# Macaron block on eight cores: rounding by conversion to int32 in place of the added constant

## The chip, the cores and the metric

One Trainium2 chip. The program runs on all eight cores, each with its own batch element and its own copy of the weights, with no exchange between them. The time is the device time in microseconds of the slowest core.

## The reference

Each of the 8 sequences of 4096 tokens (1024 wide, f32) goes through FFN, attention, FFN, with a residual around each. Cut to what matters here:

```python
def _weight_quant(w):
    scale = 1.0 / jnp.clip(jnp.mean(jnp.abs(w)), 1e-05)
    return jnp.clip(jnp.round(w * scale), -1.0, 1.0) / scale
def _act_quant(x):
    scale = 127.0 / jnp.clip(jnp.max(jnp.abs(x), axis=-1, keepdims=True), 1e-05)
    return jnp.clip(jnp.round(x * scale), -128.0, 127.0) / scale
def _bitlinear(x, w):
    return jnp.einsum('bsi,oi->bso', _act_quant(x), _weight_quant(w))
def ffn(x):                                   # w_gate, w_up 4096x1024, w_down 1024x4096
    return _bitlinear(silu(_bitlinear(x, w_gate)) * _bitlinear(x, w_up), w_down)
x = x + 0.5 * ffn(layernorm(x))
x = x + attn(layernorm(x))                    # projections, cumulative sums along the tokens
x = x + 0.5 * ffn(layernorm(x))
```

So every activation and every weight of the FFN is rounded to a whole number, half to even; the matmuls then run on whole numbers in bf16.

## The kernel before

A core works through its 4096 tokens in 8 chunks of T = 512, each of TT = 4 token tiles of 128. A chunk is: FFN 1, attention, FFN 2. There are 16 FFNs in all. PE does the matmuls and all transposes, DVE and ACT evict PSUM, GpSimd and SyncE issue DMAs, and semaphores (cV, cS, cT, cG count the finished operations of DVE, ACT, PE, GpSimd) order everything by hand: `cV.wait(TE)` is a wait of PE for all that DVE has been given so far. Each engine works in program order; a DMA that is issued from ACT's queue goes out when ACT gets to it.

**Rounding.** MAGIC is 1.5 x 2^23. A value to which it is added in f32 is left rounded to a whole number in the low bits. Before a transpose ACT writes x * A + B with MAGIC contained in the bias (L480 for the input of an FFN, L605 for the hidden activations, 4096 wide), PE transposes the f32 values into PSUM (L382, L385), and the eviction subtracts MAGIC and writes bf16: on DVE at L395, on ACT at L403.

**transpose_quads** takes up to four quads here. A quad is eight 128x128 transposes into two PSUM banks (1024 columns), evicted by one instruction; quads 0 and 2 by DVE, 1 and 3 by ACT. `savedV`, `savedS` hold the counts for which PE waits before it writes a pair of banks; without the argument `saved` they are taken from cV.n and cS.n when the function is called.

**An FFN** is emit_ffn_pre (statistics on DVE, L480 on ACT, four quads into aq), then emit_ffn_rest: gate and up matmuls for 8 blocks of 512 columns (L564, L569), weights loaded from ACT's queue by gu_load (L511, L513), evicted by silu on ACT (L531) and product and maximum on DVE (L534, L540); then the four L605 on ACT, one per token tile, and behind them one call of transpose_quads per tile (16 quads into hq); then, if it is given, pre_next (emit_ffn_pre of the next chunk, in 7 of the 16 FFNs); then the down projection, whose weights come through dn_load from ACT's queue (L627) to L646.

**The ternary stream** runs once, at the start (emit_tern_stream). For each of the three weights SyncE loads 16 pieces of 128x2048 f32 for the mean of the absolute value (ACT, L221), and then 16 pieces again to be rounded: tern_piece has DVE scale and add MAGIC (L275), subtract it and take the minimum with 1 (L278), take the maximum with -1 and write bf16 (L284), and GpSimd writes the piece to DRAM (L289). There are four input buffers `tpc`, two of them in the region that attention uses as OAR. Chunk 0's gate and up loads wait for the DMAs of the gate and up pieces (dTG, dTU).

**Attention** transposes with evac="copy" (L393, L401), and copies three columns on DVE (L752 to L754) ahead of the projections (L716).

## Time and profile before

| | us |
|---|---|
| median of 2 timed runs | 6535.3 |
| lowest, highest | 6461.62, 6608.97 |
| the profiled execution | 6457.37 |
| its span on the slowest core, core 2 | 6456.3 |
| spans of all cores | 6358.7 to 6456.3 |
| mean granted clock of TensorE, by core | 0.806 to 0.818 |

| engine | busy us | share |
|---|---|---|
| PE | 3955.0 | 61% |
| PE weight load | 2069.5 | 32% |
| DVE | 2275.2 | 35% |
| ACT | 1309.7 | 20% |
| POOL | 479.5 | 7% |

The profile is one execution, read on its slowest core; core 2 here. Busy shares are means over stages with different limits. All cores do the same work. The profiled execution's time, 6457.37, is what the durations of the rows belong to; the median is that of two other executions.

### The profile page before, as it was taken

Reading aid. Unit: us, or ns where it says so; the run is one execution under the profiler, and the core shown is the slowest. Engines: PE = TensorE matmul, PEld = TensorE weight load, DVE = VectorE, ACT = ScalarE, POOL = GpSimd, SP = SyncE. Lnnn points to the kernel's source line nnn. Section 1 sums busy time; section 2 is a strip of 40 time slices with the busy share of each in tenths; the row PEclk is TensorE's granted clock in tenths of the full one; section 3 lists DMA queues with packets and bytes.
Section 4 is the critical chain, followed back from the end, with each engine's and each line's share of the span. In section 5 each row is a group of like instructions: output and inputs, shape, how many; then the busy total and the mean of one; then the engine's idle time right before and its main releaser. Section 6 shows DMA issues by size and latency. Waiting matters only on the chain.

```text
span 6456.3 us, 52991 instructions; the slowest of 8 cores (6358.7 to 6456.3 us)
## 1 busy us (share of the span) xinstructions
PE 3955.0 (61%) x19026; PEld 2069.5 (32%) x19026; DVE 2275.2 (35%) x3475; ACT 1309.7 (20%) x1600; POOL 479.5 (7%) x505
## 2 busy tenths in 40 slices
PE   0008738775468647686377745686476863687557
PEld 0004414343233323344143432333233441333323
DVE  3443163222532244231642235322532316412352
ACT  2112112122121221221121221212112211202211
POOL 0000020001100020000200021000200012000200
PEclk6559858797789878898699977898698986899679
DMA  7993522335224343235224352243432362242522
GB/s 227 291 301 97 114 51 92 124 95 101 65 72 157 82 82 105 71 119 119 51 92 138 97 87 84 72 150 87 68 107 97 97 122 51 79 133 91 94 82 97
DMA packets 229199, 699.74 MB, mean 108 GB/s; under 512 B 22096, under 2 KB 22096, under 8 KB 224848
## 3 DMA queue, kind: packets, MB, share of 16 engines
q10 hardware_dynamic: 110592, 402.70, 19.7%
q0 software_dynamic: 76576, 159.41, 13.8%
q1 hardware_dynamic: 41776, 134.24, 6.6%
q8 instruction: 159, 2.61, 0.2%
q14 instruction: 96, 0.79, 0.0%
HBM read 788.55 MB, written 41.94 MB: 129 GB/s over the span
## 4 chain that ended last, share of the span: by engine, by line
PE 46%; DVE 20%; DMA 17%; ACT 10%; issue 6%; POOL 1%; DVEq 0%; ACTq 0%; SPq 0%; POOLq 0%
PE PB L564 11%; PE PB L569 11%; PE PB L646 9%; DMA sarena<-sc_d 8%; PE PB L382 7%; PE PB L716 5%; DVE pool L534 3%; DMA sarena<-sc_u 3%; ACT pool L605 2%; DMA pool<-wgt 2%; DMA pool<-wdt 2%; ACT pool L732 1%; DMA pool<-wut 1%; ACT pool L531 1%; DVE smal L540 1%
## 5 line engine op out<-in xcount | busy, mean ns | idle before, releaser
L564 PE MATMUL PB<-sarena,poolb 128*128 128x512 bf16 x4096 | 1589.0, 388 | 319.0 <-DMA sarena<-sc_u 119.9
L569 PE MATMUL PB<-sarena,poolb 128*128 128x512 bf16 x4096 | 1586.9, 387 | 0.0
L646 PE MATMUL PB<-sarena,poolb 128*128 128x512 bf16 x4096 | 963.0, 395 | 179.7 <-DMA sarena<-sc_d 179.2
L382 PE MATMUL PB<-ident,pool 128*128 128x128 f32 x2464 | 441.7, 339 | 853.8 <-ACT pool L480 359.9
L534 DVE SCALAR_TENSOR_TENSOR pool<-PB,smal,pool 128x512 f32<-128x512 f32 x512 | 381.9, 746 | 1327.6 <-ACT pool L531 1326.9
L564 PEld LDWEIGHTS PB<-sarena,poolb 128*128 128x128 bf16 x4096 | 406.1, 99 | 887.6 <-issue 447.4
L382 PEld LDWEIGHTS PB<-ident,pool 128*128 128x128 f32 x2464 | 385.6, 181 | 882.4 <-issue 882.4
L646 PEld LDWEIGHTS PB<-sarena,poolb 128*128 128x128 bf16 x4096 | 400.1, 100 | 738.4 <-issue 350.8
L531 ACT ACTIVATE pool<-PB,smal 128x512 f32<-128x512 f32 x512 | 326.8, 684 | 1435.2 <-PE PB L569 1389.6
L569 PEld LDWEIGHTS PB<-sarena,poolb 128*128 128x128 bf16 x4096 | 406.2, 99 | 480.0 <-issue 39.7
L716 PE MATMUL PB<-poolb 128*128 128x256 bf16 x3072 | 408.4, 301 | 156.8 <-ACT pool L732 125.0
L659 DVE SCALAR_TENSOR_TENSOR xsb<-PB,smal,xsb 128x512 f32<-128x512 f32 x64 | 43.6, 744 | 1137.1 <-PE PB L646 1137.1
L716 PEld LDWEIGHTS PB<-poolb 128*128 128x128 bf16 x3072 | 325.1, 107 | 240.1 <-issue 171.4
L540 DVE TENSOR_REDUCE smal<-pool 128x1 f32<-128x512 f32 x512 | 351.2, 686 | 54.3 <-DVE pool L534 1.9
L992 PE MATMUL PB<-poolb 128*128 128x512 bf16 x512 | 203.7, 576 | 262.3 <-DMA poolb<-wpt 150.5
L395 DVE TENSOR_SCALAR poolb<-PB 128x1024 bf16<-128x1024 f32 x160 | 196.0, 1225 | 472.7 <-PE PB L385 472.7
L696 POOL DMA_DIRECT2D poolb<-wk1t x64 | 45.8, 720 | 4142.6 <-PE PB L646 4054.3
L605 ACT ACTIVATE pool<-pool,smal 128x4096 f32<-128x4096 f32 x64 | 238.0, 3789 | 61.5 <-DVE smal L589 57.3
L979 PE MATMUL PB<-bprow,onesrb 1*128 1x512 bf16 x64 | 29.8, 616 | 354.0 <-DVE poolb L903 354.0
L403 ACT ACTIVATE poolb<-PB,smal 128x1024 bf16<-128x1024 f32 x160 | 176.0, 1109 | 250.3 <-PE PB L385 250.3
L230 PE MATMUL PB<-smal,onesc 128*1 128x1 f32 x6 | 0.6, 164 | 340.8 <-DVE smal L227 340.8
L732 ACT ACTIVATE pool<-PB,bsb 128x256 f32<-128x256 f32 x384 | 145.2, 489 | 281.6 <-PE PB L716 281.4
(132 smaller groups left out, 2591.4 us busy)
## 6 DMA issues: line engine op xcount, KB each, us to landing
sarena<-sc_g ACTq DMA_DIRECT2D x256, 512.0 KB, 4.2
sarena<-sc_u ACTq DMA_DIRECT2D x256, 512.0 KB, 5.3
sarena<-sc_d ACTq DMA_DIRECT2D x256, 512.0 KB, 3.8
pool<-wgt SPq DMA_DIRECT2D x32, 1024.0 KB, 11.4
pool<-wut SPq DMA_DIRECT2D x32, 1024.0 KB, 11.9
pool<-wdt SPq DMA_DIRECT2D x32, 1024.0 KB, 13.2
poolb<-wk1t POOLq DMA_DIRECT2D x64, 512.0 KB, 9.0
poolb<-wq1t POOLq DMA_DIRECT2D x64, 512.0 KB, 7.5
```

The source lines that it names most:

```text
L382: TE.transpose(out=PB[:, b * 1024 + j * 128: b * 1024 + (j + 1) * 128], in_=s_, identity=ident[:, :])
L395: cV.inc(V.tensor_scalar(out=dst, in0=pt, scalar1=MAGIC, scalar2=None, op0=ALU.subtract))
L531: cS.inc(S.activation(out=sl, in_=pb[ttg * 4 + (tt % 2)][:, :], func=AF.Silu, scale=cg[:, tt:tt + 1]))
L534: cV.inc(V.scalar_tensor_tensor(out=hbuf[:, tt, ob_ * 512:(ob_ + 1) * 512], in0=pb[ttg * 4 + 2 + (tt % 2)][:, :], scalar=cu[:, tt:tt + 1], ...
L540: cV.inc(V.reduce_max(out=hpart[:, tt * 8 + ob_:tt * 8 + ob_ + 1], in_=hbuf[:, tt, ob_ * 512:(ob_ + 1) * 512], axis=AXX, apply_absolute_va ...
L564: TE.matmul(out=pb[ttg * 4 + (tt % 2)][:, :], lhsT=aq[:, tt, ic, :], rhs=gsl[:, bsel * 2048 + ic4 * 512: bsel * 2048 + (ic4 + 1) * 512], s ...
L569: tl_ = TE.matmul(out=pb[ttg * 4 + 2 + (tt % 2)][:, :], lhsT=aq[:, tt, ic, :], rhs=usl[:, bsel * 2048 + ic4 * 512: bsel * 2048 + (ic4 + 1) ...
L605: cS.inc(S.activation(out=hbuf[:, tt, :], in_=hbuf[:, tt, :], func=AF.Identity, scale=s2v[:, tt:tt + 1], bias=magic_ap))
L646: tl_ = TE.matmul(out=pb[tt * 2 + obk][:, :], lhsT=hq[:, tt, ic, :], rhs=dsl[:, bsel * 2048 + ic2 * 1024 + obk * 512: bsel * 2048 + ic2 * ...
L716: tl_ = TE.matmul(out=pb[et][:, 0:HT], lhsT=aw_tile(dc, et), rhs=xn2T[:, dc, rhs_off + th * HT: rhs_off + th * HT + HT], start=(dc == 0), ...
L732: sl2 = S.activation(out=out_fm[:, et, out_off + th * HT: out_off + th * HT + HT], in_=pb[eh * 4 + ei][:, 0:HT], func=func, bias=bias_ap[: ...
L992: tl_ = TE.matmul(out=pb[th * 4 + (tt % 2) * 2 + eb][:, :], lhsT=OB_[:, dc, tt * 128:(tt + 1) * 128], rhs=aw_tile(dc, 0)[:, 0:0 + 512] if ...
```

## The change

The constant MAGIC goes. Scaled values go through the transposes unrounded, and the rounding is done by writing to an int32 tile and converting back. Two columns serve this: dcol is added before the conversion and nm128_ap after it. At the start a small sequence on DVE converts 1.5 and sets them by the result: 128.5 and -128 if the conversion truncates, 0 and 0 if it rounds. The instructions are the same either way.

- transpose_quads with evac="submagic": the eviction is two instructions instead of one, on DVE (PSUM to int32 qiV, qiV to bf16) and on ACT (PSUM to int32 qiS, qiS to bf16), with a wait of the engine for its own operations before each. The count that frees the banks within a call is taken after the first.
- tern_piece: four DVE operations instead of three: scale and minimum with 1.4375, maximum with -1.4375, add dcol into int32 (qiT), add nm128_ap into bf16. The input buffer is given back after the third.
- Two of the four input buffers tpc move to the region of KB, which is part of hbuf, as qiV, qiS and qiT take the place they had. ACT's first gate and up loads of chunk 0 therefore wait for DVE's last operation of the stream as well (tern_done["v"]).
- L605 loses its bias operand, and the two Bq operations their second constant.
- In attention DVE waits for ACT's copies ahead of its three small copies.

```diff
@@ -101,6 +102,10 @@
     bsb = E(nc.sbuf_tensor("bsb", [128, 3 * DC], F32))
     smal = E(nc.sbuf_tensor("smal", [128, 288], F32))
     mean1 = E(nc.sbuf_tensor("mean1", [1, 8], F32))
+    qi32 = pool.bitcast(I32)
+    qiV = qi32[:, 16392:17416]
+    qiS = qi32[:, 17416:18440]
+    qiT = qi32[:, 18440:20488]
     stats = smal[:, 0:48]
     mv = smal[:, 48:56]
     rstd = smal[:, 56:60]
@@ -127,11 +132,12 @@
     qc = smal[:, 168:176]
     xnc = smal[:, 176:184]
     preS = [smal[:, 192:224], smal[:, 224:256]]
-    magic_ap = smal[:, 184:185]
+    c128_ap = smal[:, 184:185]
     cmb = smal[:, 188:191]
     epsln_ap = smal[:, 185:186]
     epskc_ap = smal[:, 186:187]
-    nmagic_ap = smal[:, 187:188]
+    nm128_ap = smal[:, 187:188]
+    dcol = smal[:, 143:144]
     PB = E(nc.psum_tensor("PB", [128, 4096], F32))
     pb = [PB[:, k * 512:(k + 1) * 512] for k in range(8)]
 
@@ -170,10 +176,21 @@
     V.memset(oarc, 0.0)
     V.memset(qc, 0.0)
     V.memset(xnc, 0.0)
-    V.memset(magic_ap, MAGIC)
+    V.memset(c128_ap, 128.0)
     V.memset(epsln_ap, EPS_LN)
     V.memset(epskc_ap, EPS_KC)
-    cV.inc(V.memset(nmagic_ap, -MAGIC))
+    cV.inc(V.memset(dcol, 1.5))
+    cV.wait(V)
+    cV.inc(V.tensor_copy(out=qi32[:, 16392:16393], in_=dcol))
+    cV.wait(V)
+    cV.inc(V.tensor_scalar(out=t1[:, 0:1], in0=qi32[:, 16392:16393],
+                           scalar1=-2.0, scalar2=-1.0,
+                           op0=ALU.add, op1=ALU.mult))
+    cV.wait(V)
+    V.tensor_scalar(out=dcol, in0=t1[:, 0:1], scalar1=128.5, scalar2=None,
+                    op0=ALU.mult)
+    cV.inc(V.tensor_scalar(out=nm128_ap, in0=t1[:, 0:1], scalar1=-128.0,
+                           scalar2=None, op0=ALU.mult))
     dB.inc(SY.dma_start(out=bsb[:, 0:DC],
                         in_=bq1.ap().rearrange("(j p) -> p j", p=128),
                         allow_slow_non_contiguous=True), 16)
@@ -197,7 +214,7 @@
 
     ttr = smal[:, 191:192]
     tpc = [tpiece[:, 0:2048], tpiece[:, 2048:4096],
-           pool[:, 16392:18440], pool[:, 18440:20488]]
+           pool[:, 4096:6144], pool[:, 6144:8192]]
     tst = [poolb[:, 12296:14344], poolb[:, 14344:16392],
            poolb[:, 8200:10248], poolb[:, 10248:12296]]
     tw_state = {"idx": 0, "slotV": [None] * 4, "stgV": [None] * 4}
@@ -272,18 +289,22 @@
         sbf = tst[bsel][:, 0:pf]
         dTI[bsel].wait(V)
         cV.wait(V)
-        cV.inc(V.tensor_scalar(out=buf, in0=buf, scalar1=sw_slot, scalar2=MAGIC,
-                               op0=ALU.mult, op1=ALU.add))
-        cV.wait(V)
-        cV.inc(V.tensor_scalar(out=buf, in0=buf, scalar1=MAGIC, scalar2=1.0,
-                               op0=ALU.subtract, op1=ALU.min))
+        cV.inc(V.tensor_scalar(out=buf, in0=buf, scalar1=sw_slot, scalar2=1.4375,
+                               op0=ALU.mult, op1=ALU.min))
+        cV.wait(V)
+        cV.inc(V.tensor_scalar(out=buf, in0=buf, scalar1=-1.4375,
+                               scalar2=None, op0=ALU.max))
+        cV.wait(V)
+        ti = qiT[:, 0:pf]
+        cV.inc(V.tensor_scalar(out=ti, in0=buf, scalar1=dcol, scalar2=None,
+                               op0=ALU.add))
+        tw_state["slotV"][bsel] = (cV, cV.n)
         cV.wait(V)
         prev = tw_state["stgV"][bsel]
         if prev is not None:
             prev[0].wait(V, prev[1])
-        cV.inc(V.tensor_scalar(out=sbf, in0=buf, scalar1=-1.0, scalar2=None,
-                               op0=ALU.max))
-        tw_state["slotV"][bsel] = (cV, cV.n)
+        cV.inc(V.tensor_scalar(out=sbf, in0=ti, scalar1=nm128_ap, scalar2=None,
+                               op0=ALU.add))
         cV.wait(G)
         osem = osems[bsel]
         osem.inc(G.dma_start(out=dst_ap, in_=sbf), 16)
@@ -367,8 +388,8 @@
         cV.wait(V)
         cV.inc(V.tensor_tensor(out=Bq, in0=mv[:, 0:8:2], in1=Aq, op=ALU.mult))
         cV.wait(V)
-        cV.inc(V.tensor_scalar(out=Bq, in0=Bq, scalar1=-1.0, scalar2=MAGIC,
-                               op0=ALU.mult, op1=ALU.add))
+        cV.inc(V.tensor_scalar(out=Bq, in0=Bq, scalar1=-1.0, scalar2=None,
+                               op0=ALU.mult))
 
     def transpose_quads(quads, evac="copy", eng="alt", saved=None):
         v0, s0 = saved if saved is not None else (cV.n, cS.n)
@@ -387,21 +408,35 @@
                        b * 1024 + len(srcs) * 128],
                 in_=srcs[-1], identity=ident[:, :]))
             pt = PB[:, b * 1024:b * 1024 + len(srcs) * 128]
+            w_ = len(srcs) * 128
             if eng == "V" or (eng == "alt" and qi % 2 == 0):
                 cT.wait(V)
                 if evac == "copy":
                     cV.inc(V.tensor_copy(out=dst, in_=pt))
+                    savedV[b] = cV.n
                 else:
-                    cV.inc(V.tensor_scalar(out=dst, in0=pt, scalar1=MAGIC,
-                                           scalar2=None, op0=ALU.subtract))
-                savedV[b] = cV.n
+                    cV.wait(V)
+                    cV.inc(V.tensor_scalar(out=qiV[:, 0:w_], in0=pt,
+                                           scalar1=dcol, scalar2=None,
+                                           op0=ALU.add))
+                    savedV[b] = cV.n
+                    cV.wait(V)
+                    cV.inc(V.tensor_scalar(out=dst, in0=qiV[:, 0:w_],
+                                           scalar1=nm128_ap, scalar2=None,
+                                           op0=ALU.add))
             else:
                 cT.wait(S)
                 if evac == "copy":
                     cS.inc(S.copy(out=dst, in_=pt))
+                    savedS[b] = cS.n
                 else:
-                    cS.inc(S.add(out=dst, in_=pt, add=nmagic_ap))
-                savedS[b] = cS.n
+                    cS.wait(S)
+                    cS.inc(S.activation(out=qiS[:, 0:w_], in_=pt,
+                                        func=AF.Identity, bias=dcol))
+                    savedS[b] = cS.n
+                    cS.wait(S)
+                    cS.inc(S.add(out=dst, in_=qiS[:, 0:w_],
+                                 add=nm128_ap))
 
     def xstage(tt):
         hs, ti = tt // 2, tt % 2
@@ -472,8 +507,8 @@
         cV.inc(V.tensor_tensor(out=pBq, in0=pmv[:, 0:8:2], in1=pAq,
                                op=ALU.mult))
         cV.wait(V)
-        cV.inc(V.tensor_scalar(out=pBq, in0=pBq, scalar1=-1.0, scalar2=MAGIC,
-                               op0=ALU.mult, op1=ALU.add))
+        cV.inc(V.tensor_scalar(out=pBq, in0=pBq, scalar1=-1.0, scalar2=None,
+                               op0=ALU.mult))
         cV.wait(S)
         sl_ = None
         for tt in range(TT):
@@ -515,6 +550,8 @@
 
         if c == 0:
             for s_, n_ in tern_done["gu"]:
+                s_.wait(S, n_)
+            for s_, n_ in tern_done["v"]:
                 s_.wait(S, n_)
         gu_load(0)
         gu_load(1)
@@ -603,8 +640,8 @@
                                    scalar1=127.0, scalar2=None, op0=ALU.mult))
             cV.wait(S)
             cS.inc(S.activation(out=hbuf[:, tt, :], in_=hbuf[:, tt, :],
-                                func=AF.Identity, scale=s2v[:, tt:tt + 1],
-                                bias=magic_ap))
+                                func=AF.Identity,
+                                scale=s2v[:, tt:tt + 1]))
             p1_cS.append(cS.n)
         for tt in range(TT):
             TE.wait_ge(cS.h, p1_cS[tt])
@@ -748,6 +785,7 @@
                   VT[:, :, tt * 128:(tt + 1) * 128])
                  for tt in (tt0, tt0 + 1)])
             if th == 0:
+                cS.wait(V)
                 cV.wait(V)
                 V.tensor_copy(out=xn2T[:, :, 0], in_=xnc)
                 V.tensor_copy(out=QB[:, :, 0], in_=qc)
@@ -1071,6 +1109,7 @@
     emit_ffn_pre(0, xsb[0], True, 0)
     emit_tern_stream()
     tern_done["gu"] = [(x, x.n) for x in dTG + dTU]
+    tern_done["v"] = [(cV, cV.n)]
     tern_done["d"] = [(x, x.n) for x in dTD]
     tern_done["ti"] = [(x, x.n) for x in dTI]
 
```

## Rows read from the trace of the kernel before

**Rows 1.** The page: its head, and the chain that ended last by engine.

```profile
span 6456.3 us, 52991 instructions; the slowest of 8 cores (6358.7 to 6456.3 us)
...
PE 46%; DVE 20%; DMA 17%; ACT 10%; issue 6%; POOL 1%; DVEq 0%; ACTq 0%; SPq 0%; POOLq 0%
```

**Rows 2.** Instruction groups by shape: busy us, mean ns of one | idle before.

```profile
L605 ACT ACTIVATE pool<-pool,smal 128x4096 f32<-128x4096 f32 x64 | 238.0, 3789 | 61.5 <-DVE smal L589 57.3 <-DVE smal L592 4.2
...
L395 DVE TENSOR_SCALAR poolb<-PB 128x1024 bf16<-128x1024 f32 x160 | 196.0, 1225 | 472.7 <-PE PB L385 472.7
L403 ACT ACTIVATE poolb<-PB,smal 128x1024 bf16<-128x1024 f32 x160 | 176.0, 1109 | 250.3 <-PE PB L385 250.3
...
L480 ACT ACTIVATE pool<-xsb,smal 128x1024 f32<-128x1024 f32 x64 | 74.1, 1228 | 42.9 <-DVE smal L475 42.9
...
L278 DVE TENSOR_SCALAR pool<-pool 128x2048 f32<-128x2048 f32 x48 | 58.9, 1227 | 5.1
...
L898 DVE SCALAR_TENSOR_TENSOR pool<-pool 128x512 f32<-128x512 f32 x32 | 22.1, 692 | 3.8 <-DVE smal L895 0.5
...
L824 ACT ACTIVATE pool<-pool 128x512 f32<-128x512 f32 x32 | 20.2, 630 | 3.2 <-ACT pool L821 0.4
```

**Rows 3.** Timeline of PE: start, length in us, instructions [idle before <-releaser].

```profile
1388.21 1.73 PE L382 MATMUL PB<-ident,pool 128*128 128x128 f32 x7 [6.76 <-ACT poolb L403]
...
1396.06 0.95 PE L382 MATMUL PB<-ident,pool 128*128 128x128 f32 x7 [1.36 <-ACT poolb L403]
...
1401.10 0.96 PE L382 MATMUL PB<-ident,pool 128*128 128x128 f32 x7 [1.35 <-ACT poolb L403]
...
1410.53 5.75 PE L646 MATMUL PB<-sarena,poolb 128*128 128x512 bf16 x17 [5.75 <-DMA sarena<-sc_d]
...
1515.64 8.84 PE L716 MATMUL PB<-poolb 128*128 128x256 bf16 x64 [3.27 <-ACT pool L732]
...
1555.18 7.18 PE L716 MATMUL PB<-poolb 128*128 128x256 bf16 x64 [1.57 <-ACT pool L401]
1565.62 4.64 PE L716 MATMUL PB<-poolb 128*128 128x256 bf16 x21 [3.27 <-ACT pool L732]
...
2888.98 1.73 PE L382 MATMUL PB<-ident,pool 128*128 128x128 f32 x7 [6.22 <-ACT poolb L403]
...
2895.69 0.96 PE L382 MATMUL PB<-ident,pool 128*128 128x128 f32 x7 [1.36 <-ACT poolb L403]
```

**Rows 4.** Timeline of ACT and its DMA queue (ACTq), the FFN from 1366.

```profile
1385.98 2.09 ACT L403 ACTIVATE poolb<-PB,smal 128x1024 bf16<-128x1024 f32 x2
1391.96 1.11 ACT L403 ACTIVATE poolb<-PB,smal 128x1024 bf16<-128x1024 f32 x1 [3.89 <-PE PB L385]
1394.80 1.11 ACT L403 ACTIVATE poolb<-PB,smal 128x1024 bf16<-128x1024 f32 x1 [1.73 <-PE PB L385]
...
1404.95 0.81 ACTq L627 DMA_DIRECT2D sarena<-sc_d  x2
```

**Rows 5.** Timelines of PE, DVE and ACT's queue, another FFN, from 1882.

```profile
1882.91 0.95 PE L382 MATMUL PB<-ident,pool 128*128 128x128 f32 x7 [1.36 <-ACT poolb L403]
...
1911.71 1.72 PE L382 MATMUL PB<-ident,pool 128*128 128x128 f32 x7 [25.12 <-ACT pool L480]
...
1887.16 0.70 DVE L327 BATCH_NORM_STATS2 smal<-xsb 128x6 f32<-128x512 f32 x1
...
1917.75 0.81 ACTq L627 DMA_DIRECT2D sarena<-sc_d  x2
```

**Rows 6.** Stretches: us; busy PE PEld DVE ACT POOL; PEclk, DMA share, GB/s.

```profile
103.80:190.60 86.80, 0.00 (x0) 0.00 (x0) 59.86 (x48) 0.00 (x0) 10.98 (x15) 0.50 1.02 280
...
1565.60:1569.00 3.40, 3.38 (x17) 2.41 (x18) 0.00 (x0) 0.00 (x0) 0.00 (x0) 0.50 1.11 200
```

**Rows 7.** Timeline of PE: first matmul of chunk 0's FFN and a later one.

```profile
480.42 0.58 PE L564 MATMUL PB<-sarena,poolb 128*128 128x512 bf16 x1 [89.17 <-DVE smal L497]
...
1727.70 0.59 PE L564 MATMUL PB<-sarena,poolb 128*128 128x512 bf16 x1 [7.88 <-DMA sarena<-sc_u]
```

More of the change, by code:

```diff
@@ L8 @@
 F32 = mybir.dt.float32
+I32 = mybir.dt.int32
 BF16 = mybir.dt.bfloat16
```

## The prediction

> **What bounds the kernel now.** I read the page first. The span is 6456.3 us on the slowest core, and the chain that ended last is 46% PE, 20% DVE, 17% DMA and 10% ACT [rows 1]. No single engine sets the end, so a change is worth what it does to the stage in which it stands. The costs of one instruction come from the groups of instructions [rows 2]. What a stage waits for comes from the timelines of the stages that the diff touches: the quantised transposes inside an FFN (PE in [rows 3], ACT in [rows 4]), those ahead of an FFN [rows 5], and the ternary stream at the start ([rows 6, 7]).
>
> The reader is to see two things there. One: within the FFN the 16 quads of transposes go in four calls of transpose_quads, one for each token tile, and every call but the first starts with counters taken at that moment, so PE waits for *all* evictions of the call before. With PE warm a call starts at 1396.06 and the next at 1401.10 [rows 3], a period of 5.04 us: four quads at some 0.9 us (seven of the eight transposes of one take 0.95), then ACT's eviction of the last, 1.11. Two: the last eviction of ACT is in front of the weight loads for the next matmuls in ACT's own queue (issue at 1404.95 [rows 4]), and PE then stands still until they land (start 1410.53, idle 5.75 [rows 3]). Nothing runs beside an eviction that could hide more of it.
>
> **The change, part by part.** Durations are those of one profiled execution of 6457.4 us. It agrees with the lower of the two timed runs (6461.62) and lies 1.2% under their median of 6535.3, whose other run is 6608.97. The sum is made against 6457.
>
> *The second pass.* Each of the 160 DVE and 160 ACT evictions (128x1024, 1.225 and 1.109 us [rows 2]) becomes two: PSUM to int32 in SBUF, then int32 to bf16. Pass one has the shape and the source of today's eviction, so I keep its duration. For pass two the trace has no int32 row. ACT, from SBUF: L480, 1024 wide with two pointer operands, takes 1.228, L605, 4096 wide, 3.789, so a column costs 2.561/3072 = 0.83 ns; L824, 512 wide with no pointer, takes 0.630, so 1024 wide 1.06, and each pointer 0.085. With one pointer, the bias, pass two costs 1.14 to 1.15. I take 1.15, with 1.06 and 1.23 as bounds. DVE: L278 moves 2048 f32 elements from SBUF to SBUF in 1.227, exactly what L395 needs for 1024 from PSUM, so SBUF to SBUF runs at twice the rate, and 1024 elements then cost what 512 cost at the single rate, 0.69 (L898) [rows 2]. If int32 loses that, it costs 1.23. I take 0.69, as the f32 row is the nearest. A wait on the engine's own last instruction costs 0.1 us on either engine (3.2 us of idle before 32 L824, 5.1 before 48 L278).
>
> The Trainium skill, "Vector Engine (DVE) Microarchitecture Reference", section 5.1, asks for one source and a destination in SBUF for that double rate and names no dtype; by it the sum is the one below, and by one that excluded int32 it would be the rival at 6757.
>
> *One call, PE warm.* Quad 1 is written 2.0 us after the call starts; ACT: pass one to 3.14, pass two 3.24 to 4.39, then quad 3: pass one 4.49 to 5.60, pass two 5.70 to 6.85, PE again at about 7.0. Against 5.04 that is +1.95. DVE ends at 2.4 + 0.1 + 0.69, then 3.3 to 4.52 and 5.3, under ACT's 6.85 even at 1.23 a pass (6.3), so DVE's second pass is covered by ACT's in this place.
>
> *First call.* ACT runs its four L605 first; its two evictions begin only at 1385.98 (2.09 for both), and PE goes on at 1388.21 [rows 3, 4]. After: two pairs of 1.11 + 1.15 with four gaps of 0.1 make 4.9, so +2.8; L605 loses its pointer bias, 0.085 each, which makes up for a tenth or two of this; I keep 2.8.
>
> *Second call, PE cold.* Quad 1 is evicted from 3.75 us after the start (1391.96), quad 3 from 6.6 (1394.80) [rows 4]; the period is 7.85 here and 6.71 in the FFN at 2888.98 [rows 3]; I take 7.1. After: pass one 3.75 to 4.86, pass two to 6.1, quad 3 pass one to 7.3, pass two to 8.53, PE at 8.7. +1.7.
>
> *Third and fourth call.* +1.95 for the third. The fourth ends with the load issue, which goes out behind the start of ACT's last pass two: 5.77 after the call's start instead of 3.85, +1.9. Where a pre_next follows (7 of 16 FFNs), the next step is DVE's statistics instead, 4.25 us after the start (1882.91 to L327 at 1887.16 [rows 5]); they start at 5.4, +1.15. Sum: 2.8 + 1.7 + 1.95 + 1.9 = 8.35 us for 9 FFNs and 7.6 for 7: 75 + 53 = 128 us.
>
> *PE's clock.* PE stands still about 1.35 us between calls now and goes on at its high level (2.4 GHz: seven transposes in 0.95 us, against 1.73 at the low one, 1.2 GHz) [rows 3]. After, it stands 2.4 us ahead of the third call and 3.2 ahead of the fourth. L716's 64 matmuls take 7.18 us behind a pause of 1.57, 8.84 behind one of 3.27, and behind another of 3.27 21 of them take 4.64 at a granted clock of 0.50 [rows 3, 6]. So pauses of this length do bring the low level, the shorter one less surely. A low call has the period of the cold one, 8.7 instead of 7.0, so +1.7; I take it for half of the two calls: 1.7 x 16 = 27 us (bounds 0 and 55).
>
> *Quads ahead of an FFN.* The same four, cold: PE at 1911.71, load issue at 1917.75, 6.04 after; then 3.75 + 1.11 + 0.1 + 1.15 + 0.1 + 1.11 + 0.1 = 7.4 to 7.5. +1.5 for 15 of them, 23 us. Chunk 0's own only moves the first weight load, +1.
>
> *Ternary stream.* 48 pieces go from three DVE operations (1.23 each from SBUF to SBUF [rows 2]) to four. DVE is busy 59.9 of the 86.8 us of such a stage now, 1.25 for each of 48, with the DMA share at 1.02 [rows 6]: DMA sets it. Four at 1.25 with 0.1 to 0.15 of gap each are 5.5 a piece, 16 x 5.5 = 88 us, just over that. Both limits close together cost more than the larger: +5 a stage, 15 us. If int32 runs at the single rate two of the four take 2.3, so 7.6 a piece, 122 us a stage, +35.
>
> *The new wait.* ACT holds gu_load of chunk 0 until DVE has ended the stream. PE starts right behind DVE's last small operation today, at 480.42 (idle until DVE's L497) [rows 7], as the loads landed long before; before other FFNs PE waits 7.88 us for the same loads [rows 7]. +7 once. Behind that wait in ACT's queue is nothing else that could run.
>
> *cS.wait(V) in attention.* Three small DVE copies now follow ACT's last copy: 0.1 to 0.5 us for 8, +3. The few set-up operations on DVE run while x is being loaded.
>
> Sum: 128 + 27 + 23 + 1 + 15 + 7 + 3 = 204, so 6457 + 204 = 6661, and I say 6660 (+3.1%).
>
> **Rivals.** *The second passes are hidden* (the other side). PSUM is free after pass one, and ACT's work in a warm call is 2 x 2.46 = 4.9, under the period of 5.04; if PE started the next call on the pass-one counts, the calls would keep their period. It decides where PE's wait counts pass one only. Against it: saved=None takes cV.n and cS.n after both passes. It would leave 2.7 us an FFN (43), and 23 + 1 + 15 + 7 + 3: 92, or 6550, under 2%.
> *int32 at the single rate on DVE.* +30 for each of three stages beyond my 5, and 1.0 for 7 statistics: 97 more, 6757. For it: no row shows otherwise. Against: the f32 rows and the address pattern, which stays the same.
> *The low clock always.* +27 and a few us more, 6690.
> *The high clock always.* 6634.
>
> **How the numbers follow.** My own case with the clock as reckoned or high 0.60 (6610 to 6690); clock low or stages lengthened further 0.17 (6690 to 6740); int32 slow on DVE 0.15 (6720 to 6790); hidden 0.06; something that takes over 200 us away 0.02. About 2% is what a measurement of this kernel can tell from no change, so 6586 is the border: slower 0.92, same 0.07, faster 0.01. The range reaches from 6590, which a cheaper ACT pass (1.06), a high clock and a stream without loss would come near, to 6780, which holds the slow int32.
>
> **What would show it.** Right: L403's line splits into two ACT groups of 160, about 1.11 and 1.15; warm calls 7.0 us apart; the issue of the down-projection's loads 5.8 after the fourth call's start; PE idle ahead of L382 up by some 100 us; DVE operations of 128x1024 from int32 at 0.69. Wrong: calls still 5.04 apart, an int32 pass of 1.2 us on DVE or far from 1.15 on ACT, or a stage of the stream over 100 us.

## The result, and the profile after

| | before | after |
|---|---|---|
| median, us | 6494.37 (10 runs) | 6668.23 (11 runs) |
| lowest to highest | 6422.15 to 6608.97 | 6653.55 to 6799.38 |
| span of the profiled execution, slowest core | 6456.3 | 6667.4 |

The changed kernel takes 1.0338 of the time before, with a 95% interval of 1.0303 to 1.0373. In some executions of either kernel the cores of one die stand at a lower clock and the time is longer; the medians contain them, the ratio doesn't, so it isn't 6668.23 / 6494.37. It is slower, as predicted: +3.4% where +3.1% was forecast against a base of 6457, and the 6660 us of the prediction lie 8 under the median. The page of the changed kernel, its head and its chain by engine:

```profile
span 6667.4 us, 53783 instructions; the slowest of 8 cores (6569.9 to 6667.4 us)
...
PE 41%; DVE 23%; DMA 15%; ACT 12%; issue 7%; POOL 1%; DVEq 1%; ACTq 0%; SPq 0%; POOLq 0%
```

Against [rows 1] the span is 211 us longer, PE's share of the chain falls from 46% to 41%, and those of ACT and DVE rise by 2 and 3 points. Line numbers moved: L382 is now L403, L646 is L683, L605 is L642, L716 is L753. The instruction groups by shape of the changed kernel (busy us, mean ns of one | idle before):

```profile
L642 ACT ACTIVATE pool<-pool,smal 128x4096 f32<-128x4096 f32 x64 | 232.1, 3697 | 61.8 <-DVE smal L626 61.8
...
L419 DVE TENSOR_SCALAR pool<-PB,smal 128x1024 int32<-128x1024 f32 x160 | 205.5, 1284 | 491.5 <-PE PB L406 489.9 <-DVE poolb L424 0.2
...
L438 ACT ACTIVATE poolb<-pool,smal 128x1024 bf16<-128x1024 int32 x160 | 183.6, 1148 | 15.4 <-ACT pool L434 0.7
...
L434 ACT ACTIVATE pool<-PB,smal 128x1024 int32<-128x1024 f32 x160 | 178.2, 1114 | 243.8 <-PE PB L406 236.3
...
L424 DVE TENSOR_SCALAR poolb<-pool,smal 128x1024 bf16<-128x1024 int32 x160 | 120.5, 753 | 17.6 <-DVE pool L419 0.5
...
L306 DVE TENSOR_SCALAR poolb<-pool,smal 128x2048 bf16<-128x2048 int32 x48 | 61.8, 1287 | 8.6 <-DVE pool L299 8.1
...
L299 DVE TENSOR_SCALAR pool<-pool,smal 128x2048 int32<-128x2048 f32 x48 | 61.7, 1286 | 5.5 <-DVE pool L295 0.5
```

The one group of 160 on ACT [rows 2] is two: 1.114 and 1.148 us. On DVE the int32 pass takes 0.753, not 1.23. L642 without its bias takes 3.697 instead of 3.789.

**Inside an FFN.** PE in the changed kernel, core 0 (start, length, instructions [idle before]), then ACT and its queue in the same stretch:

```profile
1410.28 1.73 PE L403 MATMUL PB<-ident,pool 128*128 128x128 f32 x7 [8.94 <-ACT poolb L438]
...
1419.30 0.95 PE L403 MATMUL PB<-ident,pool 128*128 128x128 f32 x7 [3.39 <-ACT poolb L438]
...
1426.34 0.96 PE L403 MATMUL PB<-ident,pool 128*128 128x128 f32 x7 [3.35 <-ACT poolb L438]
...
1436.88 3.62 PE L683 MATMUL PB<-sarena,poolb 128*128 128x512 bf16 x8 [6.86 <-DMA sarena<-sc_d]
```

```profile
1405.33 1.11 ACT L434 ACTIVATE pool<-PB,smal 128x1024 int32<-128x1024 f32 x1
1406.54 1.15 ACT L438 ACTIVATE poolb<-pool,smal 128x1024 bf16<-128x1024 int32 x1
1407.78 1.11 ACT L434 ACTIVATE pool<-PB,smal 128x1024 int32<-128x1024 f32 x1
1408.98 1.15 ACT L438 ACTIVATE poolb<-pool,smal 128x1024 bf16<-128x1024 int32 x1
...
1428.43 1.12 ACT L434 ACTIVATE pool<-PB,smal 128x1024 int32<-128x1024 f32 x1 [2.23 <-PE PB L406]
1429.64 1.15 ACT L438 ACTIVATE poolb<-pool,smal 128x1024 bf16<-128x1024 int32 x1
1430.88 1.11 ACT L434 ACTIVATE pool<-PB,smal 128x1024 int32<-128x1024 f32 x1
1432.08 1.15 ACT L438 ACTIVATE poolb<-pool,smal 128x1024 bf16<-128x1024 int32 x1
1432.15 0.81 ACTq L664 DMA_DIRECT2D sarena<-sc_d  x2
```

This is [rows 3, 4] again with every step longer. The second call starts at 1410.28, when ACT has done four passes instead of two behind its last L642. The third call starts 7.04 us before the fourth (1419.30, 1426.34), where it was 5.04. The loads for the down projection are issued at 1432.15, behind the start of ACT's last pass and 5.81 us after the fourth call's start; PE waits for them until 1436.88. Over the whole kernel the wait of L382 for ACT's eviction, 154.3 us before, is 100 us longer, as the prediction had named among its signs. The row of PE's waits after (us, times, longest):

```profile
PE PB L403 <- ACT poolb L438: 254.4, 48, 10.4
```

**By stage.** The table is worked out from the timelines of all eight cores, as means over the cores; "call n" is the time from the start of call n of transpose_quads to that of the next. n is how often the stage occurs. The last column is n times the difference.

| stage | n | before | after | sum, us |
|---|---|---|---|---|
| start to the first gate matmul | 1 | 467.9 | 487.6 | +19.7 |
| call 1 | 16 | 12.85 | 15.47 | +41.9 |
| call 2 | 16 | 7.06 | 8.79 | +27.7 |
| call 3 | 16 | 5.05 | 8.12 | +49.0 |
| call 4 to the down projection, no pre_next | 9 | 8.66 | 11.13 | +22.2 |
| call 4 to the first transposes of pre_next | 7 | 28.31 | 30.32 | +14.1 |
| those transposes to the down projection | 7 | 10.83 | 12.25 | +9.9 |
| transposes ahead of FFN 2 to its gate matmul | 8 | 13.49 | 15.25 | +14.1 |
| attention | 8 | 234.04 | 235.44 | +11.2 |
| all other stages | | | | -7 |

They add up to the +203 us by which the mean of the eight spans went from 6419.0 to 6621.6. Each column is one profiled execution, and unchanged stages differ between executions: the 16 down projections, which only v2 touches, sum to between 1033 and 1045 us in the other kernels here.

### The profile page after: what moved, and what is told of

Read it like the earlier page. It is cut to its first block, busy times and chain, and to the rows that moved or that the text cites. A ratio compares the mean times of both kernels' runs of the same rounds, so it can differ in the third digit from the quotient of the medians.

```text
span 6667.4 us, 53783 instructions; the slowest of 8 cores (6569.9 to 6667.4 us)
## 1 busy us (share of the span) xinstructions
PE 3962.1 (59%) x18745; PEld 2113.3 (32%) x19026; DVE 2470.1 (37%) x3687; ACT 1489.9 (22%) x1760; POOL 488.6 (7%) x505
## 4 chain that ended last, share of the span: by engine, by line
PE 41%; DVE 23%; DMA 15%; ACT 12%; issue 7%; POOL 1%; DVEq 1%; ACTq 0%; SPq 0%; POOLq 0%
PE PB L606 11%; PE PB L601 10%; PE PB L683 8%; DMA sarena<-sc_d 8%; PE PB L753 5%; PE PB L403 5%; DMA sarena<-sc_u 3%; DVE pool L571 3%; ACT pool L434 2%; ACT pool L642 2%; ACT poolb L438 2%; DVE smal L577 1%; ACT pool L769 1%; ACT pool L568 1%; ACT pool L515 1%
## 5 line engine op out<-in xcount | busy, mean ns | idle before, releaser
L606 PE MATMUL PB<-sarena,poolb 128*128 128x512 bf16 x4096 | 1582.5, 386 | 189.3 <-DMA sarena<-sc_u 148.6
L601 PE MATMUL PB<-sarena,poolb 128*128 128x512 bf16 x3927 | 1518.7, 387 | 171.8 <-DVE smal L577 98.7
L683 PE MATMUL PB<-sarena,poolb 128*128 128x512 bf16 x4000 | 938.3, 389 | 226.2 <-DMA sarena<-sc_d 220.9
L403 PE MATMUL PB<-ident,pool 128*128 128x128 f32 x2464 | 477.9, 358 | 958.4 <-ACT pool L515 366.2
L403 PEld LDWEIGHTS PB<-ident,pool 128*128 128x128 f32 x2464 | 416.4, 192 | 986.8 <-issue 986.8
L683 PEld LDWEIGHTS PB<-sarena,poolb 128*128 128x128 bf16 x4096 | 394.9, 100 | 765.5 <-issue 351.6
L753 PE MATMUL PB<-poolb 128*128 128x256 bf16 x3072 | 417.3, 304 | 166.3 <-ACT pool L769 125.1
L753 PEld LDWEIGHTS PB<-poolb 128*128 128x128 bf16 x3072 | 328.8, 108 | 254.7 <-issue 182.9
L419 DVE TENSOR_SCALAR pool<-PB,smal 128x1024 int32<-128x1024 f32 x160 | 205.5, 1284 | 491.5 <-PE PB L406 489.9
L642 ACT ACTIVATE pool<-pool,smal 128x4096 f32<-128x4096 f32 x64 | 232.1, 3697 | 61.8 <-DVE smal L626 61.8
L434 ACT ACTIVATE pool<-PB,smal 128x1024 int32<-128x1024 f32 x160 | 178.2, 1114 | 243.8 <-PE PB L406 236.3
```

The lines of the kernel that those rows point to most:

```text
L403: TE.transpose(out=PB[:, b * 1024 + j * 128: b * 1024 + (j + 1) * 128], in_=s_, identity=ident[:, :])
L419: cV.inc(V.tensor_scalar(out=qiV[:, 0:w_], in0=pt, scalar1=dcol, scalar2=None, op0=ALU.add))
L434: cS.inc(S.activation(out=qiS[:, 0:w_], in_=pt, func=AF.Identity, bias=dcol))
L601: TE.matmul(out=pb[ttg * 4 + (tt % 2)][:, :], lhsT=aq[:, tt, ic, :], rhs=gsl[:, bsel * 2048 + ic4 * 512: bsel * 2048 + (ic4 + 1) * 512], s ...
L606: tl_ = TE.matmul(out=pb[ttg * 4 + 2 + (tt % 2)][:, :], lhsT=aq[:, tt, ic, :], rhs=usl[:, bsel * 2048 + ic4 * 512: bsel * 2048 + (ic4 + 1) ...
L642: cS.inc(S.activation(out=hbuf[:, tt, :], in_=hbuf[:, tt, :], func=AF.Identity, scale=s2v[:, tt:tt + 1]))
```

## The experiments

Each time stands beside runs of the kernel before on the same chip; a ratio is to that kernel, with its 95% interval. Stage means are over all eight cores of the profiled execution.

### The change in two halves

**e1_stream.** The stream as changed (four operations, moved buffers, the new wait in ACT's queue); quads, L605 and attention as before.

> The kernel before with the ternary stream of the changed kernel alone (four DVE operations a piece, the two moved input buffers, ACT's wait for DVE's last operation of the stream); the quads keep the added constant. Theory (the stream and its wait are an addition of their own, paid once): 19 to 21 us more than before, 1.003; in the profile the first gate matmul some 20 us later, of which 12 to 13 lie in the stream and 7 to 8 in the load behind the wait. Rival (the stream costs nothing on its own, it only shifts what the quads pay): under 5 us.

**e2_quads.** The other half: the quads' two passes and attention's wait, with the stream as before. Because qiS is ACT's and shares its place with a stream buffer again, I had to add one wait:

```diff
-           pool[:, 4096:6144], pool[:, 6144:8192]]
+           pool[:, 16392:18440], pool[:, 18440:20488]]
...
             cV.wait(SY)
+            cS.wait(SY)
```

> The changed kernel without its stream: the three DVE operations of before, buffers where they were, no wait for DVE's last operation. All FFN quads keep two passes, and attention keeps its new wait. Theory (sum of parts): 180 to 185 us more than before, 1.028 to 1.030, and together with the stream alone the whole of the change. Rival (the parts hide each other): the two do not add up to the whole by more than 20 us.

Measured: e1 1.0015 (0.9987 to 1.0042), e2 1.0341 (1.0303 to 1.0379). So nearly all of the change is in the quads. e1's first gate matmul starts at 489.2 us against 467.9, calls 1 to 3 are as before (12.85, 7.07 and 5.04 us), and the 20 us which that is worth lie within the interval of its ratio. e2 is higher than its expectation of 1.028 to 1.030, and part of that is mine: the added wait holds the stream's first loads for ACT, the first rounding stage starts at 119.0 us instead of 104.1, and the first gate matmul at 485.6 instead of the 467.9 of before, 0.3% of the time that neither kernel has to pay in this way. The halves add to 1.0356, with the whole at 1.0338, within the intervals.

### Is it the wait for both passes?

**e3_held.** The quads keep their two passes, but the counts of one call go to the next, so that PE waits for *pass one* of the quad that had the same banks. That changes two things at once: the second pass is no longer waited for, and neither are the other quads of the call before. e4 makes the second of these changes in the kernel that has no second pass, so the two are read together. The wait for a tile's own 4096-wide operation stays in both.

```diff
-            transpose_quads(
+            held = transpose_quads(
...
-                evac="submagic", saved=hq_saved)
+                evac="submagic", saved=hq_saved, held=held)
```

(held replaces savedV and savedS in the function, which now returns them.)

> The changed kernel with one thing different: from one call of transpose_quads to the next inside an FFN the counts for which PE waits are handed on, so that PE waits for pass one of the quad that held the same banks, and not for both passes of the whole call before. Theory (PE's wait for all evictions turns the second pass into time on the path): the third call's period falls from 8.1 to about 5.0 us, where ACT's two pairs of 2.46 us set it, no pause of PE over 2 us between the calls 2 to 4, and the kernel gains 60 to 100 us on the changed one, about 1.02 against before. Rival (ACT's work alone sets the calls, the wait does not matter): under 20 us gained.

**e4_before_held.** The same edit in the kernel before.

> The kernel before with the same handing on of counts. Theory: the third call's period falls from 5.04 to about 3.6 us, PE's own pace at the high level (four quads of 0.9), the second from 7.0 to 5.5 or 6; 16 FFNs x 3 to 4.5 us: 50 to 70 us less than before, 0.990. Rival (the end of the last eviction sets the load issue anyhow, so nothing is gained): no change.

Measured: e3 1.0054 (1.0024 to 1.0083), e4 0.9896 (0.9864 to 0.9927). e4's ratio (0.990 expected) and its third call (3.61 us) are as expected, but not its first two: call 1 falls from 12.85 to 5.65 us and call 2 grows from 7.06 to 10.91, where 5.5 to 6 was expected. e3 gives back 160 us (mean of spans 6621.6 to 6461.1) where 60 to 100 were expected. These are the timelines of PE and of ACT in e3, core 6 (L406 there is L403 of the changed kernel, L437 and L441 the two passes, L646 the 4096-wide operation):

```profile
1372.01 1.73 PE L406 MATMUL PB<-ident,pool 128*128 128x128 f32 x7 [9.26 <-ACT pool L646]
...
1383.80 1.73 PE L406 MATMUL PB<-ident,pool 128*128 128x128 f32 x7 [5.83 <-ACT pool L437]
...
1396.33 0.95 PE L406 MATMUL PB<-ident,pool 128*128 128x128 f32 x7 [0.51 <-ACT pool L437]
...
1405.59 1.01 PE L688 MATMUL PB<-sarena,poolb 128*128 128x512 bf16 x2 [8.19 <-DMA sarena<-sc_d]
```

```profile
1367.94 14.51 ACT L646 ACTIVATE pool<-pool,smal 128x4096 f32<-128x4096 f32 x4 [3.78 <-DVE smal L630]
1382.55 1.11 ACT L437 ACTIVATE pool<-PB,smal 128x1024 int32<-128x1024 f32 x1
1383.75 1.15 ACT L441 ACTIVATE poolb<-pool,smal 128x1024 bf16<-128x1024 int32 x1
...
1401.17 1.15 ACT L441 ACTIVATE poolb<-pool,smal 128x1024 bf16<-128x1024 int32 x1
1401.25 0.81 ACTq L669 DMA_DIRECT2D sarena<-sc_d  x2
```

PE goes on at 1383.80, behind the *first* pass one of ACT, where the changed kernel waits for four passes. From 1382.55 to the load issue at 1401.25 ACT runs its 16 passes with next to no pause; that stretch is now set by ACT's work alone. From ACT's first 4096-wide operation to the down projection, no pre_next, the means are 37.8 us before, 47.6 after, 37.7 in e3 and 32.9 in e4. My expectation had counted the wait between the warm calls and left out the first one, which is the longest: call 1 shortens from 15.47 to 5.46 us, while call 2 gets 2.3 longer.

Side by side e3 and e4 say what the second pass costs when nobody waits for it without need:

| mean us | e4, one pass | e3, two passes |
|---|---|---|
| calls 1 to 3 together | 20.2 | 20.3 |
| call 4 to the down projection, no pre_next | 8.60 | 13.36 |
| call 4 to the first transposes of pre_next | 28.30 | 30.61 |

The calls themselves are as long with two passes as with one. The passes come out behind them instead, ahead of the load issue in ACT's queue. In ratios the change costs 3.4% with the counts of before (1.0338) and 1.6% with the counts handed on (1.0054 against 0.9896). Some 60 us of that lie in the two rows behind call 4; the rest is what the handing on doesn't touch: the quads ahead of an FFN, the start and attention.

### Which engine's second pass?

**e5_act_one_pass.** ACT's eviction is one instruction (its half of the values isn't rounded), DVE's stays two.

```diff
-                    cS.inc(S.activation(out=qiS[:, 0:w_], in_=pt,
-                                        func=AF.Identity, bias=dcol))
+                    cS.inc(S.add(out=dst, in_=pt, add=nm128_ap))
```

> The changed kernel with ACT's evictions of the quantised quads in one pass, straight to bf16: the rounding of those quads (half of all) is left out. DVE keeps its two passes. Theory (inside a call ACT's four passes end last and cover DVE's): the third call's period falls from 8.1 to about 5.4 to 5.5 us, where DVE's four passes (1.28 + 0.75, twice, with gaps) end, and the first from 15.5 to about 12.9, as before. Rival (both engines' second passes weigh alike): half of the increase goes, third call 6.6, first 14.2.

**e6_dve_one_pass.** The mirror image: one instruction on DVE (its half isn't rounded), two on ACT.

> The changed kernel with DVE's evictions of the quantised quads in one pass (the rounding of those quads is left out), ACT's in two. Theory: the periods of the calls stay at 15.5, 8.8 and 8.1 us, as ACT's passes end last; only the 7 statistics behind an FFN start about 1 us earlier. Rival (both weigh alike): third call 6.6, first 14.2.

| mean us | before | after | e5 | e6 |
|---|---|---|---|---|
| call 1 | 12.85 | 15.47 | 12.58 | 15.47 |
| call 2 | 7.06 | 8.79 | 7.51 | 8.80 |
| call 3 | 5.05 | 8.12 | 5.92 | 8.13 |
| mean of the spans | 6419.0 | 6621.6 | 6491.8 | 6621.8 |

One execution each (6544.46 and 6667.54 us), read by the stages. Taking DVE's second pass away changes no call; taking ACT's away gives back 130 of 203 us. Call 3 was expected at 5.4 to 5.5 us in e5 and takes 5.92. Two rows of PE in e5, core 1, and two in e6, core 1:

```profile
1406.09 0.96 PE L403 MATMUL PB<-ident,pool 128*128 128x128 f32 x7 [1.70 <-DVE poolb L424]
...
1411.98 1.04 PE L403 MATMUL PB<-ident,pool 128*128 128x128 f32 x7 [2.21 <-DVE poolb L424]
```

```profile
2207.37 0.96 PE L403 MATMUL PB<-ident,pool 128*128 128x128 f32 x7 [3.29 <-ACT poolb L433]
...
2214.41 0.96 PE L403 MATMUL PB<-ident,pool 128*128 128x128 f32 x7 [3.35 <-ACT poolb L433]
```

In e5 the releaser is DVE's second pass, and the two calls lie 5.89 us apart; in e6 it is still ACT, 7.04 apart. So DVE's pass is the next in line, 0.8 us above the period before, covered by ACT's. Only where DVE's statistics follow the quads does it show in e6: call 4 to the transposes of pre_next goes from 30.32 to 29.33.

### The clock

**e7_no_pause.** In calls 3 and 4 PE transposes 16 blocks more, ahead of the real ones and over the same banks, which are written again by the real ones. They only fill the pause.

```diff
+            if tt >= 2:
+                for b in (0, 1):
+                    TE.wait_ge(cV.h, free[0][b])
+                    TE.wait_ge(cS.h, free[1][b])
+                    for j in range(8):
+                        TE.transpose(out=PB[:, b * 1024 + j * 128:
+                                            b * 1024 + (j + 1) * 128],
+                                     in_=hbuf[:, tt, j * 128:(j + 1) * 128],
+                                     identity=ident[:, :])
```

> The changed kernel with 16 transposes more ahead of the third and of the fourth call, into banks that pass one has freed, whose result is overwritten: they shorten PE's pause of 2.4 to 3.3 us by 1.8 to 3. Theory (pauses of that length bring the low clock, which costs the call 1.1 us in the mean): the third call's period is 7.0 us in all FFNs in place of 7.0 to 9.3, mean 8.1, the fourth to the down projection some 0.6 us shorter, together 25 to 30 us, 0.996 of the changed kernel. Rival (the longer calls come from something else than the clock, such as evictions that run slower): the period stays at 8.1 or grows by the work added.

Measured: 1.0276 (1.0243 to 1.0310), mean of spans 6598.3, 23 under the changed kernel. PE in e7, core 0:

```profile
1415.48 0.95 PE L403 MATMUL PB<-ident,pool 128*128 128x128 f32 x7 [1.28 <-ACT poolb L438]
...
1419.00 1.91 PE L655 MATMUL PB<-ident,pool 128*128 128x128 f32 x16
...
1422.52 0.95 PE L403 MATMUL PB<-ident,pool 128*128 128x128 f32 x7 [1.61 <-ACT poolb L438]
```

The pause is 1.3 to 1.6 us instead of 3.4, and the mean of call 3 is 7.04 in place of 8.12. The granted clock during the transposes of call 3, as a mean over the 128 third calls of all cores (16 FFNs on 8 cores), is 1.00 before, 0.77 in the changed kernel and 1.00 in e7, and 92 of the 128 lie under 0.75 in the changed kernel, none before or in e7. Pauses ahead of these calls are 1.4 us before, 2.7 to 3.6 after and 0.9 to 1.8 in e7. e7 also gives PE more work ahead of the call, so it shows what the low clock costs, not which of the two keeps it high. Call 4 to the down projection goes from 11.13 to 10.41, and with pre_next from 30.32 to 29.73. 16 x 1.08 + 9 x 0.72 + 7 x 0.59 = 28 us is the clock's part.

### The two waits

**e8_before_cs_wait.** The kernel before with attention's wait alone.

```diff
             if th == 0:
+                cS.wait(V)
                 cV.wait(V)
```

> The kernel before with the wait of DVE for ACT's copies ahead of the three small copies in attention, and nothing else. Theory (the wait moves the first projection by 0.7 us and its pause over 2 us brings the low clock, 0.9 more): first transposes to first projection 9.9 instead of 9.1 us, the projections of the first half 34.6 instead of 33.7, 12 to 14 us in all, 1.002. Rival (the wait is covered, and what the changed kernel loses in attention follows from other things): both stay within 0.2 us.

Measured: 1.0016 (0.9994 to 1.0039). The ratio can't be told from 1; the timelines show the mechanism. The row is PE's first projection matmuls of a chunk in the changed kernel, core 0:

```profile
1526.20 8.84 PE L753 MATMUL PB<-poolb 128*128 128x256 bf16 x64 [2.25 <-DVE pool L792]
```

In the kernel before, core 2, a later chunk, the same place reads:

```profile
3002.96 7.18 PE L716 MATMUL PB<-poolb 128*128 128x256 bf16 x64 [1.56 <-ACT pool L401]
```

PE waits 0.7 us longer, for the three small copies, and then needs 1.66 longer for the 64 matmuls. Not every chunk is slow: over all cores the 64 take more than 8 us in 5 of 64 chunks before and in 36 of 64 in e8, and the mean granted clock during them is 0.985 before and 0.886 in e8. So the wait brings the low clock in about half of the chunks. In the means, first transposes to first projection is 8.97 to 9.27 us in before, e1, e4 and v1, which lack the wait, and 9.54 to 9.89 in the eight kernels (changed kernel, e2, e3 and e5 to e9) that have it (9.13 and 9.74 on average), and the projections behind it take 34.1 against 34.9. That makes 1.4 us for each of 8 chunks.

**e9_no_stream_wait.** The changed kernel without ACT's wait for the stream's last operation ahead of chunk 0's loads.

```diff
-            for s_, n_ in tern_done["v"]:
-                s_.wait(S, n_)
```

> The changed kernel without ACT's wait for DVE's last operation of the ternary stream ahead of the first weight loads of chunk 0. Theory: the loads go out while the stream still runs, and PE's first gate matmul comes about 1 us behind the stream's last DVE operation instead of 9; 8 us once. Rival (the loads compete with the stream for the DMA engines and lengthen it by what is gained): the first gate matmul stays where it is.

One execution, 6694.65 us, too few to tell 6 us in the whole, so only the stage is read. These are PE's first gate matmul in the changed kernel, core 0, and then in e9, core 6:

```profile
486.25 0.63 PE L606 MATMUL PB<-sarena,poolb 128*128 128x512 bf16 x1 [99.33 <-DMA sarena<-sc_u]
```

```profile
484.64 0.59 PE L599 MATMUL PB<-sarena,poolb 128*128 128x512 bf16 x1 [96.68 <-DVE smal L532]
```

The releaser changes from the DMA to DVE, and the matmul starts 1.1 us behind the stream's last operation instead of 8.9: 7.8 us. But the loads are now issued at 388.04, at the start of the last rounding stage, and that stage is 92.8 us long instead of 89.9 (90.2 to 95.5 on the eight cores, where the changed kernel has 89.9 or 90.0 on each), as if they took bandwidth from it. On balance the first gate matmul comes 5.7 earlier (481.9 against 487.6).

The stream's stages themselves, mean us (phase means are the loads for a weight's mean, stages the rounding of one weight):

| | stage 1 | phase 2 | stage 2 | phase 3 | stage 3 | last operation ends at |
|---|---|---|---|---|---|---|
| before | 82.4 | 56.3 | 84.7 | 55.1 | 84.8 | 466.7 |
| e8 (stream as before) | 82.8 | 56.1 | 84.0 | 57.4 | 88.2 | 472.7 |
| e4 (stream as before) | 83.9 | 56.7 | 86.0 | 57.2 | 88.3 | 477.0 |
| after | 89.3 | 52.9 | 89.6 | 52.8 | 89.9 | 478.7 |
| e1 (stream as after) | 89.0 | 53.8 | 89.2 | 54.3 | 89.6 | 480.0 |

A stretch in the changed kernel (us; busy PE PEld DVE ACT POOL; PEclk, DMA share, GB/s) answers to [rows 6]:

```profile
105.00:194.50 89.50, 0.00 (x0) 0.00 (x0) 81.35 (x64) 0.00 (x0) 14.54 (x15) 0.50 0.93 287
```

DVE is busy 81.35 of 89.5 us with 64 operations, and the DMA share fell from 1.02 to 0.93: the stage has passed from the DMA queues to DVE, and it lasts 89.3 us on every core, where before it lasted 76.5 to 88.3. With DVE as the bound a stage lasts 89.0 to 89.9 in all six of these; with DMA as the bound it varies from 82 to 88. The mean phases behind a DVE-bound stage are some 3 us shorter; I take it that their loads run ahead, which no run here shows.

### Versions

**v1_dve_first.** The kernel before with held counts, and with all quads of the first two token tiles evicted by DVE, as ACT is busy with its four L605 then.

```diff
-                evac="submagic", saved=hq_saved)
+                evac="submagic", eng="V" if tt < 2 else "alt",
+                saved=hq_saved, held=held)
```

> The kernel before with the counts handed on and DVE alone evicting the quads of the first two token tiles, while ACT is still busy with its four 4096 wide operations; the last two tiles alternate. Theory (the phase is set by ACT's evictions standing behind those operations): from the first of them to the down projection 28 to 29 us instead of 37.8 before and 32.9 with the counts alone, 16 FFNs, 0.978 to 0.982 against before. Rival (DVE's eight evictions of 1.23 us become the bound and nothing is gained on the counts alone): 0.990.

**v2_early_loads.** v1, and the weight loads go into ACT's queue ahead of the evictions: the first two of the down projection ahead of the quads, the first gate and up loads ahead of emit_ffn_pre's work.

```diff
         dn_load(0)
         dn_load(1)
+        held = None
+        for tt in range(TT):
+            TE.wait_ge(cS.h, p1_cS[tt])
+            held = transpose_quads(
```

> The kernel before with counts handed on and DVE first, and the first two weight loads of each matmul loop issued earlier from ACT's queue: those of the down projection behind the four 4096 wide operations and ahead of the evictions, those of gate and up at the start of the statistics for that FFN. Theory (the first matmul waits for a load that was issued behind the last eviction): PE starts the down projection about 5 instead of 8.5 us after the fourth call's start, gate and up 6 to 7 us instead of 13.4 after the first transposes and under 2 instead of 7.5 us between down projection and the next chunk; 16 x 3.5 + 8 x 6 + 7 x 5.5 = 140 us less than with DVE first alone, 0.950 against before. Rival (the clock: PE is at the low level behind every pause anyhow, or the early loads collide with others): under 60 us, 0.963 or more.

Measured: v1 0.9719 (0.9682 to 0.9757), v2 0.9409 (0.9313 to 0.9506), 6090.64 us. v2 beats both kernels. Both gain more than was expected (0.978 to 0.982 and 0.950). The down projection's start in v1, core 1, then in v2, core 3:

```profile
1375.90 4.39 PE L652 MATMUL PB<-sarena,poolb 128*128 128x512 bf16 x13 [5.74 <-DMA sarena<-sc_d]
```

```profile
1330.96 7.07 PE L659 MATMUL PB<-sarena,poolb 128*128 128x512 bf16 x32 [1.35 <-ACT poolb L406]
```

The wait for the loads, 5.74 us, is gone in v2; what is left is the last eviction. PE's wait for sarena<-sc_d over the whole kernel was 194.6 us in v1 and is this in v2:

```profile
PE PB L659 <- DMA sarena<-sc_d: 89.8, 130, 3.2
```

From ACT's first 4096-wide operation to the down projection v1 takes 26.0 us and v2 22.6, against 37.8 before; in v2 the quads ahead of FFN 2 reach its gate matmul in 7.31 instead of 13.49. From a down projection to the next chunk's gate matmul it is 6.6 us instead of 7.4 in v1, where under 2 was expected. Some 65 us of v2's gain over v1 lie within the gate, up and down projections, and for those I have no cause.

## Why the prediction was right

Step by step, predicted and measured, as sums over the kernel:

| step | predicted, us | measured, us |
|---|---|---|
| first call, 16 x 2.8 | 45 | 41.9 |
| second call, 16 x 1.7 | 27 | 27.7 |
| third call, 16 x 1.95, high clock | 31 | 32 (49.0 less 16 x 1.08) |
| fourth, 9 x 1.9 and 7 x 1.15 | 25 | 26 (36.3 less 9 x 0.72 and 7 x 0.59) |
| the clock between calls | 27 | 28 |
| quads ahead of an FFN, 15 x 1.5 | 23 | 24.0 |
| start: chunk 0's quads, stream, new wait | 23 | 19.7 |
| attention's wait | 3 | 11.2 |
| other stages | 0 | -7 |

The mechanism held. That the total comes out within 8 us of the median is luck in part: attention's wait was 8 too low, and the other stages' -7 and the first call's 3 too much made up for it.

- **The second pass lies bare, and ACT's sets it.** Shown: e6 changes no call, e5 gives back 130 us. The durations held: 1.15 predicted for ACT's, 1.148 measured; 0.69 for DVE's, 0.753 measured. The 0.06 in between is what a pointer operand costs DVE (last section), which the prediction had counted for ACT and not for DVE. The Trainium skill, "Vector Engine (DVE) Microarchitecture Reference", section 5.1, lists a double rate for operations with one source that have source and destination in SBUF, and names no dtype for it; the trace agrees for int32, as 1024 elements take 0.753 us from SBUF against 1.284 from PSUM. The rival of an int32 pass at the single rate falls with that.
- **DVE's part.** The claim that it is covered even at 1.23 a pass was never put to the test, since it took 0.753. What e5 adds is that without ACT's pass DVE's would set a period of 5.9.
- **PE waits for both passes.** This was the step against the rival of hidden passes. e3 beside e4 shows that the rival's mechanism is real: where PE waits for pass one alone, calls 1 to 3 are as long as with one pass (20.3 and 20.2 us). The code simply doesn't do that. e3 lies only 42 us above the kernel before, but that isn't what hidden passes leave: handing on the counts also does away with waits that the kernel before has too, as e4's 1% shows. Against e4 the second pass still costs 88 us in spans and 1.6% in ratio, close to the 92 us that the prediction put to this rival; of these its 43 us inside the FFNs were 61. The place where the rival's picture falls short is the fourth call, 4.8 us longer in e3 than in e4 without a pre_next, as the load issue stands behind ACT's passes.
- **The clock.** Predicted as half of two calls. Third calls of the changed kernel's core 0 have periods from 7.03 to 9.28, and the mean over all cores, 8.12, is 1.08 over e7's, two thirds of the 1.7 of a low call. For the fourth it is less, 0.72 and 0.59. The sum came out as reckoned: 92 of 128 third calls are low, more than half, and for the fourth a low clock costs less than was put for it.
- **The start.** Terms of 1, 15 and 7. The new wait cost 7.8, as sized. The stage was reckoned at 88 us by DVE's work, measured 89.3 to 89.9. The +15 for three stages can't be judged to a few us: the last operation ends 12.0 later than in the profile of before, but unchanged streams end between 464.2 (v1) and 477.0 (e4), changed ones between 478.7 and 481.8. The reason given, that two limits close together cost more than the larger, no run shows: the stage takes 89.3 us on all eight cores, so DVE alone sets the length. The +5 a stage came out near the mark because the stage that the prediction had read, 86.8 us, was a long one; its mean over the cores is 82.4, and the three stages grew by 6.9, 4.9 and 5.1 us. That is luck.
- **Mis-sized: attention's wait.** "0.1 to 0.5 us for 8" was 1.4 for 8. The wait itself is 0.6, and some 0.8 are the slower projections behind a longer pause, a clock effect (0.886 granted in e8 against 0.985) that the prediction had reckoned for the quads and not here. The other stages' -7 about hid it. Of those 1.4 are L605's missing bias, 0.09 us in 16 first operations; the rest lies within what unchanged stages differ by from one execution to another.

## What to carry to other kernels

Where an instruction is added behind a PSUM read, the first question is which count the next writer waits for: a count taken after the second pass makes PE pay for work that doesn't hold its banks. Passing the banks' counts from call to call needs no further instruction. It took the changed kernel from 1.0338 to 1.0054, but 1% of that the kernel before gains from it as well (0.9896); what it takes off the cost of the change is about half, 3.4% to 1.6%. Then look at what stands behind evictions in the same queue: weight loads put ahead of them took another 3% (0.9719 to 0.9409).

## What wasn't expected of the hardware

- The length of a pause doesn't decide the clock by itself. Behind 3.39 and 3.35 us of idle PE went on at its high level (1419.30 and 1426.34 above, 0.95 for seven transposes), and behind 2.85 it was low. PE in the changed kernel, another FFN, and two stretches (columns as above; granted clock 1.00 is 2.4 GHz, 0.50 is 1.2 GHz):

```profile
4234.50 1.73 PE L403 MATMUL PB<-ident,pool 128*128 128x128 f32 x7 [2.85 <-ACT poolb L438]
...
4243.78 1.58 PE L403 MATMUL PB<-ident,pool 128*128 128x128 f32 x7 [2.65 <-ACT poolb L438]
```

```profile
1419.20:1423.00 3.80, 3.68 (x32) 3.48 (x32) 2.24 (x3) 1.51 (x2) 0.00 (x0) 1.00 0.00 0
...
4236.00:4240.00 4.00, 4.00 (x21) 4.00 (x20) 2.04 (x2) 1.60 (x2) 0.00 (x0) 0.50 0.00 0
```

  The call from 4234.50 has a period of 9.28 instead of 7.04. What decides between them stays open. In all 128 third calls of the changed kernel the pause is between 2.65 and 3.63 us, and 36 of them still have a granted clock of 1.00.
- A DMA-bound stage isn't steady: the same stream took 81.5 to 83.9 us in its first stage and 84.5 to 88.3 in its third (before, e4, e8 and v1), and its end moved by 13 us from one execution to another. As a DVE-bound stage it stays within 1 us.
- int32 costs ACT nothing: f32 from PSUM to int32 takes 1.114 us against 1.109 to bf16 before. On DVE an operand read from a pointer in place of a constant costs 0.06: 1.284 against 1.225 from PSUM, 1.287 against 1.227 from SBUF. It isn't the int32: L275 of the kernel before, f32 to f32 with a pointer, takes 1.288.
